# Paired row-tiled max products, d-major stacks, written-out loops, and value sums taken by ScalarE

### What does this kernel compute?

```python
# x: (2, 128, 32, 32); 8 heads of 16; N = 32*32 = 1024 pixels
h = _group_norm(x, norm_gamma, norm_beta)
qkv = jnp.einsum('oc,bchw->bohw', qkv_w, h) + qkv_b[None, :, None, None]
q, k, v = jnp.split(qkv, 3, axis=1)
q, k, v = (heads(q), heads(k), heads(v))          # (B, 8, 1024, 16)
attn = jax.nn.softmax(jnp.einsum('bhnd,bhmd->bhnm', q, k) * 16 ** -0.5, axis=-1)
out = jnp.einsum('bhnm,bhmd->bhnd', attn, v)
x = x + (jnp.einsum('oc,bchw->bohw', proj_w, out) + proj_b)
# then two deformable 3x3 convolutions (offsets from a 3x3 convolution,
# bilinear samples), each with group norm, ReLU, and x added before the last ReLU
```

### What was edited?

The bias is added and the high part rounded to bfloat16 in one ScalarE operation out of PSUM; VectorE takes the rest out of PSUM again. The columns of the q and k weights (and the biases) are permuted on the chip, so that the projected rows come d-major, and one load fills several slots of a stack. Two further tensors, the twins, hold on partitions 64 to 127 the high and middle parts of q and of the second half of k. A max product uses only the four products of high and middle parts, 64 rows: one for keys 0 to 511 on partitions 0 to 63 (stack), one for keys 512 to 1023 on partitions 64 to 127 (twins), issued one behind the other; the pace counts pairs. Stacks of groups 2 and 3 and the weights of the convolutions are transferred later, from GpSimd's and SyncE's queues. ScalarE, no longer VectorE, copies the value sums out of PSUM. Loops over the groups are written out on every engine. The bias matmul of the offset convolution becomes bfloat16 with 9 rows.

```diff
-MAX_PACE = (4, 4, 4, 4, 4, 4, 4, 4)
-TAKE_O_AT = 8
+MAX_PACE = (2, 2, 2, 2, 2, 2, 2, 2)
+TAKE_AT = 6
...
+        def store_rows(engine, g, op, part):
...
+            engine.dma_start((q_rows, k_rows)[op][g, part], parts[half:half + CH // 2, u, part, :]
+                             ).then_inc(rows_out[op][g][part], STEP)
+        def load_slots(engine, g, op, slots, copies, first, count):
+            rows = (q_rows, k_rows)[op][g, first:first + count].rearrange("s (d h) n -> (s d) (h n)", h=GROUP)
+            dst = (q_stack, k_stack)[op][HD * slots:HD * (slots + copies * count), g * GROUP * PIX:(g + 1) * GROUP * PIX]
+            if copies > 1:
+                rows = rows.unsqueeze(0).to_broadcast([copies, count * HD, GROUP * PIX])
+            engine.dma_start(dst, rows).then_inc(stacks_in[op][g], STEP)
...
+        def load_twins(engine, g):
+            for part in range(2):
+                engine.wait_ge(rows_out[0][g][part], STEP)
+                rows = q_rows[g, part].rearrange("(d h) n -> d (h n)", h=GROUP)
+                engine.dma_start(q_twin[g % 2][64 + 32 * part:96 + 32 * part, 0:GROUP * PIX],
+                                 rows.unsqueeze(0).to_broadcast([2, HD, GROUP * PIX])).then_inc(twins_in[g], STEP)
...
@@ sync
             stack_up(sp, 0, 0)
+            load_twins(sp, 0)
+            stack_up(sp, 1, 0)
+            load_twins(sp, 1)
...
+            for s in range(2 * GROUPS):
+                if s == 2:
+                    wait_stacks(sp, 2)
+                if s == 3:
+                    wait_stacks(sp, 3)
+                step_rows(s // 2, s % 2)
+                if s in (1, 3):
+                    sp.wait_ge(max_scores, (s + 1) * MAXT)
+                    load_twins(sp, s // 2 + 2)
+            sp.wait_ge(max_scores, 2 * GROUPS * MAXT)
...
+            sp.dma_start(wdc_slots[:, :, 1:TAPS, :], wdc_taps[:, :, 0:TAPS - 1, :]).then_inc(wdc_in, STEP)
@@ gpsimd
                 if g == 0:
-                    stack_up(pool, 1, 0)
-                    nc.gpsimd.memset(cur[:, :, :, :], 0.0).then_inc(border_set, 1)
+                    pool.wait_ge(max_in, STEP)
+                    for late in (2, 3):
+                        for op in range(2):
+                            stack_up(pool, late, op)
@@ scalar
-                        nc.scalar.activation(whole[:, 2 * b + op, half * HALF:(half + 1) * HALF], ps[:, n % 4, :],
-                                             ACT.Identity, bias=qk_b[:, op:op + 1]).then_inc(whole_ready, 1)
+                        nc.scalar.activation(parts[:, 2 * b + op, 0, half * HALF:(half + 1) * HALF], ps[:, n % 4, :],
+                                             ACT.Identity, bias=qk_b[:, op:op + 1]).then_inc(high_ready, 1)
...
-            with act.Fori(0, GROUPS) as g:
+            def take_o(n):
+                act.wait_ge(probs_used, PBUF + (n + 1) * UNITS)
+                nc.scalar.copy(o_all[:, n, :], ps[:, 6 + n % 2, :]).then_inc(o_taken, 1)
+            for g in range(GROUPS):
                 for u in range(2 * UNITS):
...
+                    if u % UNITS == TAKE_AT and (g or u >= UNITS):
+                        take_o(2 * g + u // UNITS - 1)
@@ vector
+                    nc.vector.scalar_tensor_tensor(out=left[b][:, op, cols], in0=ps[:, n % 4, :], scalar=qk_b[:, op:op + 1],
+                                                   in1=parts[:, u, 0, cols], op0=ALU.add, op1=ALU.subtract
+                                                   ).then_inc(left_ready, 1)
@@ tensor
-                if keys == 0:
-                    pe.wait_ge(max_taken, (g * 2 + half) * MAXT + (i + 1))
-                last = nc.tensor.matmul(ps[:, 2 + 2 * (i % 2) + keys, :], q_stack[0:STACK, head_cols(g, j, qt * 128, 128)],
-                                        k_stack[0:STACK, head_cols(g, j, keys * HALF, HALF)], start=True, stop=True)
+                pe.wait_ge(max_taken, (g * 2 + half) * MAXT + (i + 1))
+                buf = 2 + 2 * (i % 2)
+                nc.tensor.matmul(ps[:, buf, :], q_stack[0:64, head_cols(g, j, qt * 128, 128)],
+                                 k_stack[0:64, head_cols(g, j, 0, HALF)], start=True, stop=True)
+                nc.tensor.matmul(ps[:, buf + 1, :], q_twin[g % 2][64:128, j * PIX + qt * 128:j * PIX + (qt + 1) * 128],
+                                 k_twin[g % 2][64:128, j * HALF:(j + 1) * HALF], start=True, stop=True).then_inc(max_scores, 1)
...
-            with pe.Fori(0, GROUPS - 1) as g:
+            for g in range(GROUPS - 1):
                 step(g, 0, ((g, 1), (g + 1, 0)))
                 step(g, 1, ((g + 1, 0), (g + 1, 1)))
...
+            pe.wait_ge(wdc_in, 2 * STEP)
```

More of the change, by code:

```diff
@@ L79 @@
 STEP = 16
+STACK_LOADS = (4, 3)
 def w_slot(k):
@@ L188, in program @@
         prm_sb = sb("prm_sb", [128, prm.shape[1]])
+        qkb_sb = sb("qkb_sb", [128, 2])
         wdc_sb = sb("wdc_sb", [128, 2, TAPS * CH])
         woff_sb = sb("woff_sb", [128, 2, TAPS, 32])
-        cbias_sb = sb("cbias_sb", [3, 2 * 32])
-        grid_sb = sb("grid_sb", [3, PIX])
+        cbias_sb = sb("cbias_sb", [9, 2 * 32])
+        bias_left = sb("bias_left", [9, 2 * 32])
+        bias_hi = sb("bias_hi", [9, 2 * 32], BF16)
+        bias_sub = sb("bias_sub", [9, 2 * 32])
+        bias9 = sb("bias9", [9, 2 * 32], BF16)
+        grid9 = sb("grid9", [9, PIX], BF16)
         coef_sb = sb("coef_sb", [128, coef.shape[1]], BF16)
@@ L267, in program @@
         v_all = carve(BATCH * KT * HEADS * 32).rearrange("p (b t h e) -> p b t h e", b=BATCH, t=KT, h=HEADS)
-        bv_sb = carve(CH)
-        early = at[0]
+        bv_sb = acc0[:, 0:CH]
         v_grp = carve(KT * GROUP * 32).rearrange("p (t j e) -> p t j e", t=KT, j=GROUP)
+        h_at = at[0]
         probs = carve(PBUF * HALF).rearrange("p (u n) -> p u n", u=PBUF)
+        parts = carve(4 * 3 * PIX // 2).bitcast(BF16).rearrange("p (u s n) -> p u s n", u=4, s=3)
+        left1 = carve(2 * PIX).rearrange("p (u n) -> p u n", u=2)
         o_all = arena[:, arena.shape[1] - 2 * GROUPS * HALF:].rearrange("p (u n) -> p u n", u=2 * GROUPS)
         recip = acc0[:, :].rearrange("p (b n) -> p b n", b=BATCH)
-        at[0] = early
+        at[0] = h_at
         h_sb = carve(BATCH * PIX).rearrange("p (b n) -> p b n", b=BATCH)
-        whole = carve(4 * PIX).rearrange("p (u n) -> p u n", u=4)
-        left = carve(2 * PIX).rearrange("p (u n) -> p u n", u=2)
-        parts = carve(4 * 3 * PIX // 2).bitcast(BF16).rearrange("p (u s n) -> p u s n", u=4, s=3)
+        left0 = carve(2 * PIX).rearrange("p (u n) -> p u n", u=2)
+        left = (left0, left1)
+        w_rows = acc0[:, CH:3 * CH]
+        q_twin = (flat[:, :, :].rearrange("p b n -> p (b n)").bitcast(BF16),
+                  cur[:, :, :, :].rearrange("p b h w -> p (b h w)").bitcast(BF16))
+        k_twin = [wdc_sb[:, :, :].rearrange("p l n -> p (l n)").bitcast(BF16)[:, n * GROUP * HALF:(n + 1) * GROUP * HALF]
+                  for n in range(2)]
         ps = ctx.enter_context(nc.psum_tensor("ps", [128, 8, HALF], F32))
-        x_in, cst_in, prm_in, bv_in, coef_in, conv_in, ones_in = [sem(n) for n in (
-            "x_in", "cst_in", "prm_in", "bv_in", "coef_in", "conv_in", "ones_in")]
+        x_in, gmat_in, cst_in, prm_in, wv_in, bias_out, bias_in, bv_in, coef_in, conv_in, ones_in = [sem(n) for n in (
+            "x_in", "gmat_in", "cst_in", "prm_in", "wv_in", "bias_out", "bias_in", "bv_in", "coef_in", "conv_in",
+            "ones_in")]
         consts_set, v_ones, border_set = sem("consts_set"), sem("v_ones"), sem("border_set")
@@ L290, in program @@
             "gn_stats", "gn_group", "gn_taken", "gn_var", "gn_sd")]
[L291 to L295, removed]
+        w_ready, h_ready, qk_mm, v_mm, v_ready = [sem(n) for n in ("w_ready", "h_ready", "qk_mm", "v_mm", "v_ready")]
+        high_ready, left_ready, mid_ready = [sem(n) for n in ("high_ready", "left_ready", "mid_ready")]
+        low_ready = [sem(f"low_ready_{o}") for o in "qk"]
+        rows_out = [[[sem(f"rows_out_{o}{g}{s}") for s in range(3)] for g in range(GROUPS)] for o in "qk"]
+        twins_in = [sem(f"twins_in_{g}") for g in range(GROUPS)]
         stacks_in = [[sem(f"stacks_in_{o}{g}") for g in range(GROUPS)] for o in "qk"]
@@ L375, in stack_up, with low_part @@
[L375 to L400, removed]
+        def low_part(engine, b, op):
+            u = 2 * b + op
+            engine.wait_ge(mid_ready, u + 1)
+            engine.tensor_sub(parts[:, u, 2, :], left[b][:, op, :], parts[:, u, 1, :]).then_inc(low_ready[op], 1)
@@ new lines, in store_rows @@
+        def store_rows(engine, g, op, part):
+            b = g // 2
+            u = 2 * b + op
+            if part == 0:
+                engine.wait_ge(high_ready, 2 * u + 2)
+            elif part == 1:
+                engine.wait_ge(mid_ready, u + 1)
+            else:
+                engine.wait_ge(low_ready[op], b + 1)
+            half = g % 2 * (CH // 2)
```

(168 more changed lines are left out.)

58 lines of the change are left out of this document (23 added, 35 removed).

### What did one profiled run look like?

One profiled execution on the slowest core, in us unless ns is written; L12 is line 12 of the kernel. 1 busy time (PEld: TensorE's weight loads), 2 busy tenths in 40 slices (PEclk: granted clock), 3 DMA queues, 4 the chain that ended last, 5 costly groups with the idle time before them and its releaser, 6 DMA issues.

```text
span 531.7 us, 8838 instructions
## 1 busy us (share of the span) xinstructions
PE 449.0 (84%) x3046; PEld 189.7 (36%) x3046; DVE 347.3 (65%) x480; ACT 235.5 (44%) x455; POOL 48.9 (9%) x82
## 2 busy tenths in 40 slices
PE   0734838999999999999889776998999899988991
PEld 0320102222222222222122223555655565556771
DVE  6654955887788787886133666466857674767743
ACT  1400005666767766776733264128133812281211
POOL 4094400000000000021001022000010001000000
PEclk9985557999999999999999995999999989999996
DMA  8299970000000000000000000000000000000101
GB/s 289 73 182 190 179 96 1 2 1 2 0 1 0 1 0 1 0 1 2 1 1 0 2 0 1 1 2 1 1 1 2 1 1 1 1 2 2 41 1 44
DMA packets 8481, 15.04 MB, mean 28 GB/s; under 512 B 2763, under 2 KB 3083, under 8 KB 8446
## 3 DMA queue, kind: packets, MB, share of 16 engines
q10 hardware_dynamic: 3772, 7.32, 7.0%
q1 hardware_dynamic: 3762, 4.81, 3.8%
q0 software_dynamic: 912, 2.43, 2.5%
HBM read 10.23 MB, written 4.26 MB: 27 GB/s over the span
## 4 chain that ended last, share of the span: by engine, by line
PE 74%; DVE 10%; ACT 6%; DMA 6%; issue 3%; ACTq 0%; SPq 0%; DVEq 0%
PE ps L1253 14%; PE ps L1076 13%; PE ps L1087 11%; PE ps L1176 11%; PE ps L1068 9%; PE ps L1161 4%; DVE mx L724 4%; DMA k_parts<-arena 3%; ACT arena L598 2%; DMA max_rows<-mxT 2%; PE ps L1049 2%; PE ps L1184 2%; ACT arena L572 2%; PE ps L1142 2%; PE ps L1193 1%
## 5 line engine op out<-in xcount | busy, mean ns | idle before, releaser
L724 DVE TENSOR_REDUCE mx<-ps 128x1 f32<-128x1024 f32 x128 | 152.8, 1222 | 49.7 <-PE ps L1068 48.5
L572 ACT ACTIVATE arena<-ps 128x512 f32<-128x512 f32 x256 | 139.1, 595 | 82.8 <-PE ps L1076 80.8
L1068 PE MATMUL ps<-arena 96*128 (+1 forms) x256 | 104.6, 427 | 14.4 <-DMA arena<-k_parts 10.7
L1076 PE MATMUL ps<-arena 98*128 (+1 forms) x256 | 98.5, 392 | 19.7 <-DMA arena<-max_rows 9.0
L1253 PE MATMUL ps<-arena 128*128 128x140 f32 (+9 forms) x576 | 80.6, 295 | 6.7 <-DVE arena L909 6.7
L588 ACT COPY arena<-ps 128x512 f32<-128x512 f32 x32 | 18.7, 585 | 127.6 <-PE ps L1176 127.6
L1253 PEld LDWEIGHTS ps<-arena 128*128 128x128 f32 x576 | 69.9, 196 | 13.8 <-DVE arena L909 8.1
L1076 PEld LDWEIGHTS ps<-arena 98*128 (+1 forms) x256 | 24.1, 97 | 123.2 <-ACT arena L572 59.7
L1087 PE MATMUL ps<-arena 128*32 128x512 f32 x512 | 67.4, 604 | 0.0
L1176 PE MATMUL ps<-wdc_sb,flat 128*32 128x256 f32 x1024 | 64.2, 392 | 0.0
L1176 PEld LDWEIGHTS ps<-wdc_sb,flat 128*32 128x32 f32 x1024 | 30.7, 112 | 27.7 <-issue 11.0
(11 more groups left out here) (121 smaller groups left out, 303.0 us busy)
## 6 DMA issues: line engine op xcount, KB each, us to landing
arena<-k_parts ACTq DMA_DIRECT2D x24, 128.0 KB, 8.9
arena<-q_parts SPq DMA_DIRECT2D x12, 128.0 KB, 4.6
k_parts<-arena ACTq DMA_DIRECT2D x6, 256.0 KB, 7.8
arena<-q_parts POOLq DMA_DIRECT2D x12, 128.0 KB, 9.8
wdc_sb<-in_w_dc ACTq DMA_DIRECT2D x1, 1024.0 KB
q_parts<-arena SPq DMA_DIRECT2D x3, 256.0 KB, 2.1
q_parts<-arena POOLq DMA_DIRECT2D x3, 256.0 KB, 4.5
coef_sb<-in_coef ACTq DMA_DIRECT2D x1, 578.2 KB, 7.3
```

The costliest lines, as they stand in the source:

```text
L572: nc.scalar.activation(probs[:, u % PBUF, :], ps[:, u % 2, :], ACT.Exp, scale=float(HD) ** -0.5).then_inc(probs_ready, 1)
L724: nc.vector.reduce_max(mx[:, i:i + 1], ps[:, buf:buf + 2, :], AX.XY).then_inc(max_taken, 1)
L1068: last = nc.tensor.matmul(ps[:, 2 + 2 * (i % 2) + keys, :], q_stack[0:STACK, head_cols(g, j, qt * 128, 128)], k_stack[0:STACK, head_cols(g ...
L1076: nc.tensor.matmul(ps[:, u % 2, :], k_stack[0:STACK + 2, head_cols(g, j, kt * 128, 128)], q_stack[0:STACK + 2, head_cols(g, j, half * HALF ...
```

### How long did it take before?

| | us |
|---|---|
| median of 3 runs (lowest, highest) | 531.91 (530.6, 533.15) |
| the profiled execution's own time | 533.47 |
| its span | 531.7 |

### What happened to the run time?

Run time went up by 8.1%.

| | us |
|---|---|
| before, median of 4 runs (lowest, highest) | 531.46 (530.6, 533.15) |
| after, median of 4 runs (lowest, highest) | 574.48 (571.72, 579.05) |
| ratio after to before, 95% interval | 1.081 (1.074 to 1.089) |
| span of the profiled execution after | 572.4 |

A forecast was written before the change was run, and what follows sets the result against it. Bound by q and k reaching their stacks and one maxima round trip until 81.12 us, then by a TensorE-ScalarE cycle to about 290 us. Sum: 532 - 8 - 9 - 0 to 1 + 1 = about 515 us, range 507 to 525.

The forecast's parts named there:

- Group 0 in its stacks some 8 us earlier: Front: group 0 with its twins is in at 37 to 39 us, about 8 us earlier, although twins add traffic.
- The round trip of the maxima 9 us shorter: Front, before the first score: row maxima's trip to DRAM and back, 10.94 plus 2.08 us, shrinks by about 9 us.
- The cycle unchanged: Attention cycle of TensorE and ScalarE: stays 3.19 us, since its chain keeps one max slot of about 0.22 us.
- Value sums on ScalarE for nothing: Attention cycle: value sums, 0.59 us each, fit ScalarE's idle 0.94 us per cycle and cost nothing.
- Written-out loops: Loops over groups: writing them out drops three table loads that mostly hide, gaining under 1 us.
- Weights late by 0 to 1 us: Tail: convolution weights, transferred later, land late and lose perhaps 0 to 1 us.
- pairs that don't overlap: Attention cycle, slower case: max slot lengthens by 0.22 us in some 50 cycles (11 us), ending about 535 us; slower 0.03.
- twins and deferred stacks take back the front's gain: Front, other half of the slower case: the gain before the first score is lost, ending about 535 us; slower 0.03.

### Why was the prediction wrong?

The forecast was 515 us, between 507 and 525 and faster than before; the kernel took 574.5 us, 43 more than before.

**The main cause: loads with an outermost dimension of two ran on two of the sixteen DMA engines.** The changed kernel fills two slots of a stack, or two of a twin, with one load whose source has a leading broadcast of 2. In it the DMA share is 0.13, two engines, for 47 us of its first 98 (43 to 62, 66 to 84 and 88 to 98 us), at 48 to 53 GB/s, with two packets in flight for 97% of the first of these stretches. Such loads are four of 256 KB and one of 512 KB a group, 1.5 MB; at 52 GB/s that is an estimated 30 us for each of the two groups that are needed first. With each of them written as one load per copy, and the same bytes in the same queues, the kernel took 523.0 us instead of 574.5, below the 531.5 us of before. With the broadcast put back for the q twins alone it took 532.6 us. A load of the same outermost dimension that reads nothing twice brought back a stretch at 0.13 and 4.5 to 5.2 us as well, so the broadcast as such is not to blame. The Trainium skill has this rule in "DMA: Bandwidth & Descriptors", section "Rules for kernel authors": a leading zero-stride broadcast of c copies confines the DMA to at most c engines. By that rule two engines are what c = 2 gives, and the traces agree, with a share of 0.13, which is two of 16. The Trainium skill adds in "DMA: Bandwidth & Descriptors", section "Why a DMA increments its semaphore by 16 and not by 1", that on the hardware queues (those of SyncE and ScalarE here) the lowest-numbered engines are the ones taken. That fits the measured total of two (7.0% and 5.7% of 16 engines) while both of these queues had work; the traces don't show the engines' numbers.

**Group 0 in its stacks some 8 us earlier: the step that failed.** The prediction costed the loads by their bytes and packet size and took for granted that they spread over all engines. It even counted the larger rows as a gain. In place of 8 us earlier, the first row maximum started 16.3 us later (63.3 against 47.0 us). With one load per copy it started at 42.2 us, 4.8 us earlier than before: the direction was right without the fault, the size too large.

**The round trip of the maxima 9 us shorter: failed for the same reason.** From the end of the first step's row maxima to the first score it took 21.6 us (81.5 to 103.1) against 15.3 before (65.8 to 81.1). For 4.3 us of them the maxima lay ready, while SyncE still issued group 1's transfers, behind a store of 19.6 us. Then the last of their own stores took 12.97 us against 10.94 before, with group 1's loads still on the two engines (share 0.13 from 88 to 98 us), and the load back 2.08 us as before. The second and third trips, which had been hidden under the steps before them, then showed (stores of 12.46 and 9.86 us in the chain): the next three steps lost 16.6 us together. With one load per copy the first trip took 5.8 us (60.4 to 66.2), 9.5 less than before, and these steps 77.6 us instead of 93.1. So the mechanism and the size of this term were right; the condition that the queues would be empty was not met.

**The cycle unchanged: held.** The reading was that each cycle's chain goes from the value products through the first score, two exponentials, the fourth score and one max slot, so that a second slot saved beside it gives nothing; it stood. The cycle is 3.17 us before and 3.21 us after, although TensorE has two slots of 0.22 us less to do in it. The pair does run side by side, in 0.39 us for both. But a pair does not cost the one slot of 0.22 us that was forecast: from the fourth score to the value products it is 0.53 us before (156.37 to 156.90 us), with one 96-row matmul in between, and 0.65 us with a pair, whose weights are loaded 0.33 us after the score's. The Trainium skill says in "TensorEngine Tiling (Array Packing)", section "Key Properties", that changing the tiling mode drains TensorE; the 0.33 us, against 0.01 us for the weights of a 96-row matmul at the same place, agree with that. Two unpaired matmuls at the pair's place made the cycle 3.32 us and the kernel 528.4 us instead of 523.0.

**Value sums on ScalarE for nothing: held.** The copies of 0.58 us fall into ScalarE's idle time, and the chain of the attention steps has none of them. Written-out loops, which were to bring under 1 us by three table loads fewer, have one such load instead of four; no run tried them alone.

**Weights late by 0 to 1 us: under-sized.** The convolutions' weights were to cost 0 to 1 us. The wait for them stalled TensorE by 2.47 us ahead of the last step, and the seventh step took 26.2 us instead of 23.2. In the kernel with one load per copy, moving the wait behind the last step brought 517.4 us instead of 523.0. That is more than the stall: 2.7 us came from the seventh step, and 3.0 us from the eighth, which started at a granted clock of 0.50 for 8 us behind the stall and at 1.00 without it; that the clock made all of the 3.0 us is not shown.

**The sum.** Without the fault the change gives 531.4 to 523.0 us, where 515 was forecast. The profiled executions of the two are 10.3 us apart (spans of 531.7 and 521.4 us), somewhat more than the medians: 15.0 us of the 17 at the front, less 2.4 us over the next six steps and 4.9 us in the last two, and 2.5 us gained after attention. Why the six steps are 2.4 us longer (0.04 us a cycle over 48 cycles gives 1.9), and what was gained after attention, was not tried. The way to the other side that the prediction named, pairs that don't overlap, was not what happened. Its other half, that twins and deferred stacks take back the front's gain, pointed at the right place, but for their amount and not for the engines that they run on. The range and the 3% for slower rested on traffic being spread evenly, which no row had shown for this form of load.

### What carries over to other kernels?

Before costing a load by its bytes, look at its outermost dimension on both sides: with two there, 256 KB are an estimated 5 us on two engines, at the 52 GB/s measured, and stores behind such loads took 10 to 26.5 us here. Write a repeated load as one load per copy; in a profile, look for a DMA share that stays at a small multiple of 1/16 while the queues have work. And where TensorE's cycle runs through another engine, look first at what lies in that chain: two max slots fewer in each cycle gave nothing here (3.17 us before, 3.21 after), as they lay beside it.

### What did the runs show of the hardware?

- Stores queued behind loads that ran on two engines waited for them: 128 KB took 2.3 us in a free stretch and 19.6 and 26.5 us behind such loads.
- Two engines with 8 KB packets moved 48 to 53 GB/s between them, at 0.31 us a packet.
- Weights for a 64-row tile were loaded 0.32 to 0.33 us after those of a 98-row matmul ahead of them, those of a 96-row one 0.01 us after.
- The same stall of 2.47 us was followed by 8 us at a granted clock of 0.50 with one load per copy and of 0.79 in the changed kernel.
